# A four-layer graph network on one core: half-precision DMA transposes for 36 more tiles

## What was changed

Layer 2's even tiles from 88 to 122 are crossed instead of turned (those from 124 on were crossed already), and all its tiles from 88 on are prepared one window earlier. The layer-3 rows of batches 1, 2, 3, 4, 6 and 7 are crossed too: they are split one tile earlier than before, into three half buffers of their own that lie on memory idle by then, and their six transposes write straight into `z3_hi` and `z3_lo`, whose layout changes so that a row tile's chunks lie together. The transposes of a batch wait for the stripes of the batch before, which read the same buffers.

```diff
-        self.crossed = layer == 1 and g >= FIRST_CROSSED and g not in TURNED_BETWEEN or layer == 2 and g >= SECOND_CROSSED
-        self.early = layer == 1 and g >= FIRST_CROSSED or layer == 2 and g >= SECOND_CROSSED
-        self.turn_at = turn_at if turn_at is not None else g - 2 if self.early else g - 1
         self.chain = batch is not None
+        if self.chain:
+            self.early, self.crossed = False, layer == 3 and batch in BATCHES_CROSSED
+        else:
+            self.early = layer == 1 and g >= FIRST_CROSSED or layer == 2 and g >= BESIDE_CROSSED
+            self.crossed = self.early and (g not in TURNED_BETWEEN if layer == 1 else g >= SECOND_CROSSED or g % 2 == 0)
+            turn_at = turn_at if turn_at is not None else g - 2 if self.early else g - 1
+        self.turn_at = turn_at
+        self.half_at = self.turn_at + 1 - part if self.chain else self.turn_at - 1
+        self.rest_at = max(self.half_at, self.turn_at)
...
+BESIDE_CROSSED = 88
 SECOND_CROSSED = 124
+BATCHES_CROSSED = (1, 2, 3, 4, 6, 7)
...
-        turns = [g - 1 - 2 * apart, g - 1 - apart, g - 1]
+        last = g - 2 if b in BATCHES_CROSSED else g - 1
+        turns = [last - 2 * apart, last - apart, last]
...
+            if not t.chain:
+                t.half_slot, t.cross_slot = t.xn % 3, t.xn % KEEP
+            else:
+                t.half_slot = 3 + (next_of("chained") - 1) % 3
+                t.cross_slot = KEEP + t.half_slot - 3
+            t.half_ago = half_users.get(t.half_slot)
...
-        z_half = [b[:, 0:D].bitcast(F16) for b in res]
+        z_half = [b[:, 0:D].bitcast(F16) for b in (*res, atts_bc, attd_bc, e_prod)]
...
             def cross_half(t):
...
+                if t.chain:
+                    wait(sp, stripe_ready, t.batch * KC)
+                    to = z3_hi[:, t.part]
...
+                sp.dma_start_transpose(to, z_half[t.half_slot][:, 0:D]).then_inc(half_crossed[s], 16)
...
+                to = z3_lo[:, t.part] if t.chain else z_cross[s][:, KC:2 * KC, :]
+                sp.dma_start_transpose(to, z_half[t.half_slot][:, D:2 * D]).then_inc(rest_crossed[s], 16)
...
+                for t in due(w - 1):
+                    if t.crossed and t.half_at == w:
+                        cross_half(t)
+                        cross_rest(t)
                 for t in due(w):
                     if t.crossed:
-                        cross_rest(t)
+                        if t.half_at == w:
+                            cross_half(t)
+                        if t.rest_at == w:
+                            cross_rest(t)
                 for t in due(w + 1):
-                    if t.crossed:
+                    if t.crossed and t.half_at == w:
                         cross_half(t)
...
             def stripe(t, side_step):
-                pe.wait_ge(z3_lo_ready, (t.batch + 1) * THREE)
+                if t.batch not in BATCHES_CROSSED:
+                    pe.wait_ge(z3_lo_ready, batch_rows[t.batch][-1].z3n + 1)
+                elif t.part == 0:
+                    for p in batch_rows[t.batch]:
+                        pe.wait_ge(half_crossed[p.cross_slot], p.cross_count * 16)
+                        pe.wait_ge(rest_crossed[p.cross_slot], p.cross_count * 16)
...
             def window(w):
                 gat = gat_of(w)
+                for t in due(w):
+                    if t.chain and t.crossed:
+                        low_rows(t)
```

More of the change, by code:

```diff
@@ L69 @@
 TURNED_BETWEEN = tuple(range(48, 70, 3))
+BESIDE_CROSSED = 88
 SECOND_CROSSED = 124
 THREE = 3
+BATCHES_CROSSED = (1, 2, 3, 4, 6, 7)
+KEEP = 6
 def order_of_tiles(NT, PURE, FREE, batches):
@@ L131, in number_tiles @@
     n = dict.fromkeys(("pn", "ln", "top", "k", "li", "x", "c", "r", "hn", "hr", "er", "rr", "an"), 0)
-    per = {}
+    per, half_users = {}, {}
     def next_of(*key):
@@ L152, in number_tiles @@
             t.xn = next_of("crossed") - 1
+            if not t.chain:
[4 more added lines that the diff above has]
+            t.half_ago = half_users.get(t.half_slot)
+            half_users[t.half_slot] = t
+            t.cross_count = next_of("cross", t.cross_slot)
         else:
@@ L156, in number_tiles @@
                 t.hn = number(t, "hn")
+            else:
+                t.z3n = next_of("z3") - 1
         if t.layer == 1:
@@ L234, in build @@
     assert PURE % THREE == 0
-    KEEP = 6
     GATS = (1, 2)
@@ L315, in build @@
         z = [sb(f"z{s}", [P, D]) for s in range(2)]
-        z3_lo = sb("z3_lo", [P, KC, THREE * P], F16)
+        z3_lo = sb("z3_lo", [P, THREE, KC, P], F16)
         b3_turned = sb("b3_turned", [P, 2, KC])
@@ L412, in build @@
         z4_f = [row_iota[:, (5 + 3 * k) * P:(8 + 3 * k) * P] for k in range(2)]
-        z3_hi = row_iota[:, 11 * P:11 * P + KC * THREE * P // 2].bitcast(F16).rearrange("p (c q) -> p c q", c=KC)
+        z3_hi = row_iota[:, 11 * P:11 * P + KC * THREE * P // 2].bitcast(F16).rearrange("p (r c q) -> p r c q", r=THREE, c=KC)
         e_diag, e_arg, e_wt, e_wt_t = (row_iota[:, (k + 1) * P:(k + 2) * P] for k in range(4))
@@ L447, in build @@
         rest_ready = sem("rest_ready")
-        half_crossed = [sem(f"half_crossed{s}") for s in range(KEEP)]
-        rest_crossed = [sem(f"rest_crossed{s}") for s in range(KEEP)]
+        half_crossed = [sem(f"half_crossed{s}") for s in range(KEEP + 3)]
+        rest_crossed = [sem(f"rest_crossed{s}") for s in range(KEEP + 3)]
         x_ready = [sem(f"x_ready{s}") for s in range(2)]
@@ L593, in cross_half @@
             def cross_half(t):
-                s = t.xn % KEEP
+                s = t.cross_slot
                 sp.wait_ge(half_ready, t.xn + 1)
-                if t.xn >= KEEP:
-                    sp.wait_ge(h_ready, crossed_tiles[t.xn - KEEP].hr + 1)
-                sp.dma_start_transpose(z_cross[s][:, 0:KC, :], z_half[t.xn % 3][:, 0:D]).then_inc(half_crossed[s], 16)
+                if t.chain:
+                    wait(sp, stripe_ready, t.batch * KC)
+                    to = z3_hi[:, t.part]
+                else:
+                    if t.xn >= KEEP:
+                        sp.wait_ge(h_ready, crossed_tiles[t.xn - KEEP].hr + 1)
+                    to = z_cross[s][:, 0:KC, :]
+                sp.dma_start_transpose(to, z_half[t.half_slot][:, 0:D]).then_inc(half_crossed[s], 16)
             def cross_rest(t):
-                s = t.xn % KEEP
+                s = t.cross_slot
                 sp.wait_ge(rest_ready, t.xn + 1)
-                sp.dma_start_transpose(z_cross[s][:, KC:2 * KC, :], z_half[t.xn % 3][:, D:2 * D]).then_inc(rest_crossed[s], 16)
+                to = z3_lo[:, t.part] if t.chain else z_cross[s][:, KC:2 * KC, :]
+                sp.dma_start_transpose(to, z_half[t.half_slot][:, D:2 * D]).then_inc(rest_crossed[s], 16)
             def load(t):
@@ L806, in add_bias @@
                     pool.wait_ge(bias_loaded[4], 16)
-                pool.wait_ge(z_ready, t.pn + 1)
+                x_read(pool, t)
                 nc.gpsimd.tensor_tensor(x1_keep[t.c % KEEP][:, :], x1_keep[t.c % KEEP][:, :], bias_bc[4][:, :], ALU.add).then_inc(x1_biased, 1)
@@ L958, in upper_parts @@
                         act.wait_ge(stripe_ready, t.batch * KC)
-                    to = z3_hi[:, :, t.part * P:(t.part + 1) * P].rearrange("p (a c) n -> p a c n", a=2)
+                    to = z3_hi[:, t.part].rearrange("p (a c) n -> p a c n", a=2)
                     nc.scalar.activation(to, psum_pair(ps_z).rearrange("p a (c n) -> p a c n", n=P), ACT.Copy).then_inc(z3_hi_ready, 1)
@@ L993, in make_half @@
             def make_half(t):
[L994 to L998, removed]
+                if ago := t.half_ago:
+                    act.wait_ge(half_crossed[ago.cross_slot], ago.cross_count * 16)
+                elif t.chain:
+                    act.wait_ge(chain_ready, 1)
+                if t.layer in (1, 3):
+                    nc.scalar.activation(z_half[t.half_slot][:, 0:D], input_of(t)[:, :], ACT.Relu, bias=nmr[t.s8][:, 0:1],
                                          scale=rstd[t.s8][:, 0:1]).then_inc(half_ready, 1)
                 else:
-                    nc.scalar.activation(z_half[t.xn % 3][:, 0:D], input_of(t)[:, :], ACT.Relu,
+                    nc.scalar.activation(z_half[t.half_slot][:, 0:D], input_of(t)[:, :], ACT.Relu,
                                          scale=shrink[t.s8][:, 0:1]).then_inc(half_ready, 1)
@@ L1090, in turn @@
                     if ago.chain:
-                        pe.wait_ge(z3_lo_ready, ago.c + 1)
+                        pe.wait_ge(z3_lo_ready, ago.z3n + 1)
                     else:
@@ L1097, in turn @@
                 last.then_inc(z_turned, 1)
+            batch_rows = [[t for t in Q if t.chain and t.batch == b] for b in range(sum(BATCHES))]
             first_use = {layer: min(t.g for t in T if t.layer == layer) for layer in (1, 2, 3, 4)}
@@ L1115, in products @@
                 if t.crossed:
-                    k = t.xn % KEEP
```

(20 more changed lines are left out.)

## The computation

```python
h = relu(layernorm(x))                       # x: 10000 x 768, 2500 edges sorted by dst
x = x + gat2(relu(gat1(h)))                  # layers 1 and 2: softmax attention over in-edges and self-loop
h = relu(layernorm(x))
x = x + gcn2(relu(gcn1(h)))                  # layers 3 and 4: normalized sum over in-edges and self-loop
# each of the four begins with  h @ W  (W is 768 x 768, f32), then adds its bias
```

## Where the time went without the edit

| | |
|---|---|
| time, median of 3 runs | 2142.08 us (2140.7 to 2143.9) |
| profiled execution, its own time | 2137.7 us |
| its span in the trace | 2135.9 us |
| TensorE (PE) busy | 2097.4 us, 98% |
| VectorE (DVE) busy | 1409.3 us, 66% |
| ScalarE (ACT) busy | 917.1 us, 43% |
| GpSimd (POOL) busy | 906.5 us, 42% |
| f32 transposes of turned tiles on PE (L1095) | 1068 matmuls, 147.7 us |
| chain that ended last | PE 91%, DVE 4%, DMA 2% |
| granted TensorE clock | 0.994 of full speed |

### Profiler output for the unedited kernel

One profiled execution on the slowest core, in us unless ns is written; L12 is line 12 of the kernel. 1 busy time (PEld: TensorE's weight loads), 2 busy tenths in 40 slices (PEclk: granted clock), 3 DMA queues, 4 the chain that ended last, 5 costly groups with the idle time before them and its releaser, 6 DMA issues.

```text
span 2135.9 us, 35015 instructions
## 1 busy us (share of the span) xinstructions
PE 2097.4 (98%) x12965; PEld 1315.4 (62%) x12965; DVE 1409.3 (66%) x3210; ACT 917.1 (43%) x1289; POOL 906.5 (42%) x1106
## 2 busy tenths in 40 slices
PE   7999999999999999999999999999999999999997
PEld 4666666656666666666566666666666666666664
DVE  8989754334667679787877577466567547875552
ACT  4444454443454445443455444333344333333331
POOL 3212157724233221255544454443245632346662
PEclk9999999999999999999999999999999999999999
DMA  5988999995555659998787554466699636776552
GB/s 184 236 222 200 217 211 176 168 201 161 193 195 191 213 193 221 227 228 207 260 294 245 192 171 141 157 244 236 228 335 324 226 115 210 237 239 220 194 195 99
DMA packets 284688, 448.98 MB, mean 210 GB/s; under 512 B 180468, under 2 KB 180666, under 8 KB 284391
## 3 DMA queue, kind: packets, MB, share of 16 engines
q1 hardware_dynamic: 244150, 274.06, 47.2%
q0 software_dynamic: 40368, 172.69, 25.3%
HBM read 235.03 MB, written 179.98 MB: 194 GB/s over the span
## 4 chain that ended last, share of the span: by engine, by line
PE 91%; DVE 4%; DMA 2%; issue 2%; POOL 1%; ACT 1%; SPq 0%; POOLq 0%; DVEq 0%; ACTq 0%
PE ps_h L1134 70%; PE ps_h L1153 11%; PE ps_z L1095 5%; PE ps_e L1232 1%; PE ps_e L1233 1%; PE ps_e L1222 1%; PE ps_e L1223 1%; DVE bn L1319 1%; DMA row_x<-in_x,perm_x 1%; DVE pre L1341 0%; DMA edge_mem<-meta_rows 0%; DVE pre L1345 0%; PE ps_e L1175 0%; DVE z_lo L1385 0%; DMA row_in_wide<-rows,pos_agg 0%
## 5 line engine op out<-in xcount | busy, mean ns | idle before, releaser
L1134 PE MATMUL ps_h<-w_hi,x_keep 128*128 128x384 f16 x2376 | 488.3, 326 | 0.0
L1134 PE MATMUL ps_h<-w_hi,z_hi 128*128 128x384 f16 x1668 | 408.1, 326 | 0.4 <-DVE w_lo L1309 0.4
L1134 PE MATMUL ps_h<-w_lo,z_hi 128*128 128x384 f16 x1668 | 408.2, 326 | 0.0
L1134 PE MATMUL ps_h<-w_hi,z_lo 128*128 128x384 f16 x1668 | 407.8, 326 | 0.0
L1134 PEld LDWEIGHTS ps_h<-w_hi,x_keep 128*128 128x128 f16 x2376 | 231.4, 98 | 149.5
L952 ACT ACTIVATE row_wide<-ps_h,grow 128x768 f32<-128x768 f32 x159 | 142.9, 899 | 361.6 <-PE ps_h L1134 353.5
L1134 PE MATMUL ps_h<-w_lo,x_keep 128*128 128x384 f16 x1188 | 290.3, 326 | 0.0
L1385 DVE TENSOR_TENSOR z_lo<-ps_z,z_hi 128x768 f16<-128x768 f32 x139 | 132.6, 954 | 211.1 <-ACT z_hi L965 210.5
L767 POOL TENSOR_SCALAR veps<-mv 128x1 f32<-128x1 f32 x158 | 42.3, 268 | 448.1 <-DVE mv L1322 445.5
L1134 PEld LDWEIGHTS ps_h<-w_hi,z_lo 128*128 128x128 f16 x1668 | 163.4, 98 | 108.3 <-issue 0.7
L1134 PEld LDWEIGHTS ps_h<-w_lo,z_hi 128*128 128x128 f16 x1668 | 163.4, 98 | 108.3 <-issue 0.7
(11 more groups left out here) (262 smaller groups left out, 3624.2 us busy)
## 6 DMA issues: line engine op xcount, KB each, us to landing
rows<-row_wide SPq DMA_DIRECT2D x159, 384.0 KB
rows<-row_wide SPq DMA_DIRECT2D x40, 385.5 KB
row_in_wide<-in_x SPq DMA_DIRECT2D x40, 384.0 KB, 4.1
row_in_wide<-rows SPq DMA_DIRECT2D x40, 384.0 KB, 5.0
x_rows<-pre SPq DMA_DIRECT2D x40, 384.0 KB, 3.6
res<-x_rows SPq DMA_DIRECT2D x40, 384.0 KB, 4.3
pure_rows<-row_wide SPq DMA_DIRECT2D x39, 384.0 KB
row_in_wide<-pure_rows SPq DMA_DIRECT2D x39, 384.0 KB, 5.6
```

The costliest lines, as they stand in the source:

```text
L1134: last = nc.tensor.matmul(ps_h[s][:, a, 0:HALF], zp[:, c, :], wp[:, c, a * HALF:(a + 1) * HALF], start=(c == 0 and zp is zh and wp is hi), ...
```

## Measured

The edit saved 0.75% of the run time.

The change takes 2124.82 us (2123.74 to 2127.4, four runs) against 2141.39 us before in the same comparison: ratio 0.9925, 95% interval 0.9911 to 0.9939, 16.6 us off by the medians. The forecast was 2116. The profiled execution took 2125.84 us, with a span of 2124.1 us.

The account below looks back on a forecast made before the run. TensorE was taken to bound every touched stretch: 2142.1 us less 29.5 (36 turned tiles at 0.82) gives 2112.6; about 3 us given back for slower edge gathers and half a microsecond for batches, hence 2116 us, range 2110 to 2131.

Parts of the forecast that it names:

- TensorE bounds every touched stretch: Beside the first edges and in the batches: TensorE is busy throughout (50.00 and 40.00 us), so removed work shortens the end directly.
- 0.82 us a turned tile: The 36 tiles no longer turned: six f32 TensorE transposes each, 0.137 us apiece, so 29.5 us removed in all.
- about 3 us given back beside the edges: Beside the first edges: slower edge gathers push the edge chain into TensorE's waits, costing about 3 us.
- these would fit: Crossed tiles beside the edges and in batches: 72 new DMA transposes should fit, having landed in 4.2 us elsewhere.
- The rival: Beside the edges: crowded gathers make TensorE wait 2 us at each of 18 edge tiles, 36 us, 2149 us; slower: chance 0.06.
- half a microsecond lost in the batches: Batches 1 to 4, 6 and 7: half a microsecond of the saving is given back.

## Review

### Why the prediction was right, and where it was too high

**Right: TensorE bounds every touched stretch, so its transposes come off the end.** Beside the first edges 16 of the 18 tiles that are now crossed are 0.65 to 0.66 us shorter, and tiles 178 to 207 (batches 1 to 4) fell from 203.49 to 195.62 us. The kernel went from 2141.39 to 2124.82 us, ratio 0.9925. The cause of the gain is the 216 transposes taken from TensorE: repeating those of the same 36 tiles in the kernel before made it 23.1 us slower.

**Mis-sized: 0.82 us a turned tile, 29.5 us in all.** That term of the forecast was the busy time of a group (24.6 us for 180 transposes). It counts the tail of the last of six transposes, under which the next matmul already runs. From the first transpose's start to the next matmul's start it is 0.655 us, so 23.6 us in all. This is the largest miss, 5.9 us. The Trainium skill, Perfetto Trace Analysis, section Tensor Engine Instruction, says that a matmul's end in the profile is estimated and not observed. This trace agrees: 0.82 us of busy time and 0.66 to the next start, for the same six.

**Right in size, in kind only in part: about 3 us given back beside the edges.** The forecast expected slower gathers of edge rows to hold up the edge attention, and TensorE with it. 18 tiles at 0.655 are 11.8 us, and the stretch gained 9.28, so 2.5 were lost (1.3 to 2.5 in the five profiles with these tiles crossed). The DMA share there rose from 0.58 to 1.06, row gathers landed in 8.5 us for 5.2, and VectorE waited 6.0 us for edge rows for 0.5. But only 0.7 us were lost where TensorE waits for the edge attention (tile 121). 0.7 went at tile 115, where it waits for a turned row's `z` (the input of its transposes), and 0.8 at the first matmul of crossed tile 94, which by the program waits for that tile's own DMA transposes. The forecast took it that these would fit, as they landed in 4.2 us elsewhere; here they took 7.6 us by the median, and with only the tiles beside the edges crossed one took 13.0. The rival, gathers so crowded that each edge tile makes TensorE wait 2 us, did not come about: what was lost is 2.5 us over 18 edge tiles.

**Wrong in size: half a microsecond lost in the batches.** Batches 1 to 4 lost nothing. Batches 6 and 7, of whose stretch the forecast shows no row, lost 3.1 of their 3.9 us, and not to their DMAs: ScalarE's pass for `z`, now one tile earlier, and its new half pass stood ahead of its copy of the running edge sum, for which TensorE waits. With the copy put ahead of the two passes their stretch fell from 84.89 to 81.83 us, the full 3.9 under before.

**Missed: a stretch that the change doesn't touch.** In the changed kernel tile 283, among the last batches, took 11.21 us for 6.91. VectorE's result pass now starts just ahead of GpSimd's first operation of a row's layer norm, the operation takes 0.96 us for 0.19, and the next row gather is issued later and lands 6.5 us after its issue for 5.0, too late for VectorE and then for TensorE, which waited 2.89 us. With VectorE's pass held until that operation was done, the changed kernel's tile took 6.91 us; with the operation held until the pass was done, the tile of the kernel before took 12.83. TensorE's own clock adds to it: after that wait the granted clock was 0.66 over 1881 to 1886 us, between its two levels (1.2 and 2.4 GHz), and 1.00 on either side; the first six transposes took 1.31 us of the stream for 0.655.

So the sum is 23.6 - 2.5 - 3.1 = 18.0 us in the touched stretches, less some 4 at tile 283 where the stall occurs; the medians differ by 16.6. The stall was in all five profiles of changed kernels without VectorE's pass held back, but how often it strikes in executions without a profile isn't known. Why VectorE's 0.21 us of idle time went away with the change stays open.

### What to carry to other kernels

Price what is taken from a pipelined engine by the distance between starts in the timeline, not by the busy time of its group. When work moves to another engine, look what stands behind it in that engine's order and who waits for that: here two passes of 1 us on ScalarE, off the path, cost most of two batches' gain. And compare a trace stage by stage, also where nothing was changed: the total showed neither the gain of 18 us nor the loss of 4 by itself.

### What the runs showed of the hardware

A GpSimd operation of 0.19 us took 0.96 when it came just after the start of a VectorE pass reading two SBUF tiles, ending with it; in the other order it kept its 0.19 us. VectorE's pass in turn took 3.00 us for 1.01 beside GpSimd's add. In five profiles such a pass ran beside the add, starting from 0.7 us ahead of it to 1.5 us behind, and each time it ended 0.83 us after the add did, while the add kept its 1.8 us; a pass that had started 0.9 us ahead was not held up. The Trainium skill, SBUF — State Buffer, section Who interferes with whom, says that a VectorE instruction with two SBUF inputs contends with a GpSimd instruction that reads SBUF, and that whichever issues first holds the other up. The first row agrees on both: VectorE's pass started first (1866.29, the operation 1866.39), and the operation ended with it. The second agrees on the contention and not on the order: the pass started first (1875.79, the add 1876.15) and was itself held up. The issue of an indirect row gather that met such a pass took 1.76 us for 1.05, too.

An f32 transpose of 128 x 128 takes 0.109 us of TensorE's stream (0.655 / 6) at a granted clock of 1.00, though each shows 0.27 us.
